# Decoder kernel, layer-normalising tails: VectorE's instructions of neighbouring tiles interleaved, and TensorE's transposes placed behind all output products

**Trace summary.** The page is one execution under the profiler, slowest core; times in us unless marked ns, Lnnn a source line. Parts: engine busy times, 40 slices in busy tenths (PEclk is TensorE's granted clock), DMA queues, the critical chain, the costliest instruction groups (busy, mean ns, idle before and its releaser), DMA issues. The chain is left out here.

```text
span 4106.3 us, 48913 instructions
## 1 busy us (share of the span) xinstructions
PE 3326.1 (81%) x18369; PEld 2148.7 (52%) x18369; DVE 2006.9 (49%) x4645; ACT 1238.4 (30%) x2331; POOL 427.5 (10%) x413
## 2 busy tenths in 40 slices
PE   4878789678869967886996788699496888888888
PEld 2465555436555543655554365555395555454555
DVE  3664446466454646645554564555211535344343
ACT  1413226151322524132252413235131323222132
POOL 1010101111010111001010100101102001010100
PEclk9889899898989988898998889899698999898989
DMA  4000100200010020001002000100585020201101
GB/s 171 6 8 16 76 20 1 90 13 13 22 66 11 1 90 13 13 22 66 11 1 89 13 13 22 66 11 1 206 304 201 1 87 9 87 8 53 43 27 66
DMA packets 53212, 209.29 MB, mean 51 GB/s; under 512 B 4976, under 2 KB 37616, under 8 KB 41328
## 3 DMA queue, kind: packets, MB, share of 16 engines
q1 hardware_dynamic: 48128, 198.85, 13.0%
q0 software_dynamic: 1536, 4.20, 0.3%
q10 hardware_dynamic: 3312, 3.02, 0.2%
HBM read 186.89 MB, written 19.16 MB: 50 GB/s over the span
## 5 line engine op out<-in xcount | busy, mean ns | idle before, releaser
L785 DVE TENSOR_REDUCE nmax<-psum 128x1 f32<-128x512 f32 (+3 forms) x768 | 391.4, 551 | 157.4 <-PE psum L659 124.2
L307 POOL TENSOR_TENSOR rstd<-rstd,consts 128x1 f32<-128x1 f32 x160 | 88.2, 551 | 2204.6 <-DVE rstd L281 2204.6
L880 ACT ACTIVATE probs_odd<-psum 128x1024 f32<-128x1024 f32 x192 | 155.7, 811 | 271.7 <-PE psum L687 189.3
L108 PE MATMUL psum<-select 128*128 128x512 f32 x520 | 192.0, 502 | 49.8 <-PEq L120 49.8
L654 PE MATMUL psum<-ks,qs 64*128 64x512 f32 (+3 forms) x768 | 174.0, 447 | 61.8 <-DVE nmax L785 60.2
L329 ACT ACTIVATE xc<-psum 128x256 f32<-128x256 f32 x144 | 55.4, 385 | 543.6 <-PE psum L314 543.6
L1726 ACT ACTIVATE exps<-exps,nmax 128x512 f32<-128x512 f32 x256 | 183.3, 716 | 71.4 <-DVE nmax L1672 70.9
L1672 DVE CUSTOM_DVE_ANT_0 exps<-psum,mrows 128x512 f32<-128x512 f32 x256 | 166.1, 689 | 67.7 <-PE psum L1619 64.6
L880 ACT ACTIVATE probs_even<-psum 128x1024 f32<-128x1024 f32 x192 | 153.8, 811 | 111.2 <-PE psum L687 74.7
L654 PEld LDWEIGHTS psum<-ks,qs 64*128 64x128 f32 x768 | 75.1, 188 | 201.1 <-DVE nmax L785 120.8
L682 PE MATMUL psum<-qs,ks 64*128 64x512 f32 (+3 forms) x768 | 165.2, 422 | 6.8 <-ACT ks L846 5.9
(11 more groups left out here) (395 smaller groups left out, 6987.3 us busy)
## 6 DMA issues: line engine op xcount, KB each, us to landing
arena<-in_w SPq DMA_DIRECT2D x23, 1028.0 KB, 7.7
arena<-in_w SPq DMA_DIRECT2D x23, 1024.0 KB, 7.9
arena<-in_pack_L_ffn SPq DMA_DIRECT2D x4, 5184.5 KB, 15.0
arena<-in_pack_L_xattn SPq DMA_DIRECT2D x4, 4744.0 KB, 14.8
arena<-in_pack_L_ffn SPq DMA_DIRECT2D x4, 4120.0 KB, 12.3
arena<-in_pack_L_attn SPq DMA_DIRECT2D x5, 2432.0 KB, 9.0
arena<-in_pack_L_attn SPq DMA_DIRECT2D x9, 1280.0 KB, 5.7
arena<-ternary SPq DMA_DIRECT2D x4, 2056.0 KB, 7.7
```

Of the source, the lines that this page charges most:

```text
L108: pe.matmul(self.psum[:, bank, :], self.select[:, 0, :], self.select[:, 0:BANK // P, :], start=True, stop=True)
L785: dve.tensor_reduce(nmax[:, p, qt, n % 2:n % 2 + 1], net.psum[:, bank_of(s), 0:w], AX.X, ALU.max, negate=True).then_inc(row_read, 1)
L880: act.activation(probs(n)[:, :, lo:T], net.psum[:, first:first + 2, lo:T], ACT.Exp, scale=scale).then_inc(probs_done, 1)
```

**Starting point.**

- median of 3 runs: 4096.31 us
- the profiled execution: its time: 4108.26 us
- its span, first to last instruction: 4106.3 us
- TensorE (PE) busy, share of the span: 3326.1 us, 81%
- VectorE (DVE) busy: 2006.9 us, 49%
- ScalarE (ACT) busy: 1238.4 us, 30%
- GpSimd (POOL) busy: 427.5 us, 10%
- mean granted TensorE clock: 0.891 of 2.4 GHz

**Reference program.**

```python
def _layernorm(x, axis=-1, eps=1e-05):
    m = jnp.mean(x, axis=axis, keepdims=True)
    v = jnp.var(x, axis=axis, keepdims=True)
    return (x - m) / jnp.sqrt(v + eps)
...
    x = x + _L0_attn_ref(_layernorm(x, axis=-1), L0_attn_w_q, L0_attn_w_k, L0_attn_w_v)
    x = x + _L0_xattn_ref(ctx_1024, ctx_1024, _layernorm(x, axis=-1), ...
...
    x = x + _L3_ffn_ref(_layernorm(x, axis=-1), ...
```

**Modification.** The steps of a tile are the same; where they stand changes.

- VectorE: `measure` is cut into `statistics`, `aggregate` and `guard`, and the new `behind_tile` issues, behind the add of tile t: BN_AGGR of tile t - 1, BN_STATS of tile t, the guard of tile t - 1 and the normalisation of tile t - 2. Behind the last add it finishes the last two tiles. All four functions use it. Low part 0 stands ahead of the last normalisation, the other three behind it.
- TensorE: in `add_output` and `wide_attention` all four turns now stand behind all output products (`turn_rest(norm, pe, 0)`), as they did in the other two functions. So the turns of tiles 0 and 1 get warm-ups too: 24 tails have two more pairs.

```diff
+def behind_tile(norm, dve, t, added):
+
+    if t:
+        aggregate(norm, dve, t - 1)
+    statistics(norm, dve, t, added)
+    if t:
+        guard(norm, dve, t - 1)
+    if t >= 2:
+        normalise(norm, dve, t - 2)
+    if t == NT - 1:
+        aggregate(norm, dve, t)
+        guard(norm, dve, t)
+        normalise(norm, dve, t - 1)
+        if norm.parts:
+            low_part(norm, dve, 0)
+        normalise(norm, dve, t)
+        if norm.parts:
+            for i in range(1, NT):
+                low_part(norm, dve, i)
...
                     weigh(t)
-                    if norm is not None and t >= 2:
-                        turn_tile(norm, pe, t - 2)
                 if norm is not None:
-                    turn_rest(norm, pe, NT - 2)
+                    turn_rest(norm, pe, 0)
...
                     if norm is not None:
-                        measure(norm, dve, t, tile_done)
-                        normalise(norm, dve, t) if t < NT - 1 else finish_norm(norm, dve)
+                        behind_tile(norm, dve, t, tile_done)
...
-                    if t:
-                        normalise(norm, dve, t - 1)
-                    measure(norm, dve, t, added)
-                finish_norm(norm, dve)
+                    behind_tile(norm, dve, t, added)
...
-                if t >= 2:
-                    turn_tile(norm, pe, t - 2)
-            turn_rest(norm, pe, NT - 2)
+            turn_rest(norm, pe, 0)
```

More of the change, by code:

```diff
@@ L270, in wait_weights, with statistics, aggregate, guard @@
     sp.wait_ge(*norm.need)
-def measure(norm, dve, t, added):
-    net = norm.net
+def statistics(norm, dve, t, added):
     dve.wait_ge(added, t + 1)
-    dve.bn_stats(net.stats[:, t, :], norm.x[:, t, :]).then_inc(norm.stats_done, 1)
+    dve.bn_stats(norm.net.stats[:, t, :], norm.x[:, t, :]).then_inc(norm.stats_done, 1)
+def aggregate(norm, dve, t):
     dve.wait_ge(norm.stats_done, t + 1)
-    dve.bn_aggr(net.mv[:, t, :], net.stats[:, t, :]).then_inc(norm.mv_done, 1)
+    dve.bn_aggr(norm.net.mv[:, t, :], norm.net.stats[:, t, :]).then_inc(norm.mv_done, 1)
+def guard(norm, dve, t):
     dve.wait_ge(norm.mv_done, t + 1)
-    dve.tensor_scalar(net.rstd[:, t:t + 1], net.mv[:, t, 1:2], LN_EPS, None, ALU.add).then_inc(norm.guarded, 1)
+    dve.tensor_scalar(norm.net.rstd[:, t:t + 1], norm.net.mv[:, t, 1:2], LN_EPS, None, ALU.add).then_inc(norm.guarded, 1)
 def normalise(norm, dve, t):
```

**Effect.** Change in run time: -2.4%.

The kernel got faster: 4003.42 us (median of 4 runs, 3995.56 to 4006.74) against 4096.48 for the kernel before on the same chip (4 runs, 4092.72 to 4099.26). The ratio is 0.9758, with a 95% interval of 0.974 to 0.9776. By the medians that is 93 us, where 70 had been forecast.

The account below looks back on a forecast made before the run. Tails were taken as bound by the order of VectorE's list, in some only at their end. Terms -35.2, -13.4, -11.7, -8.4, -2.2 and +1.2 sum to -69.7 us, taking the median 4096.3 to 4026.6; range 4000 to 4054.

Parts of the forecast that it names:

- The prices: VectorE holding times without a wait behind: add or normalisation 0.33 to 0.34 us, statistics 0.35, BN_AGGR 0.10.
- rival C: Neighbouring VectorE instructions don't overlap and a wait costs nothing: half the gain in softmax tails, 4061 us; chance 0.06.
- Rival E: Roots take longer with VectorE busier, every normalisation waits as before, tails don't shorten: 4096 us; chance 0.03.
- B: Clock low in softmax and division tails, a warm-up pair and turn taking 1.38 us: 24 us lost, 4050; chance 0.11.
- D: Half clock in all tails, TensorE needing 5.2 us from the products' end to the last turn: 4115 us; chance 0.03.
- Two terms of the sum: Tail changes: L1_ffn's four tails -2.2 us in all; L0_ffn's and L2_xattn's eight +0.15 each, +1.2 in all.
- rival A: Clock rises behind the tails, at about 21 stage starts, up to 1.8 us each: all 3989 us, half 4008; chance 0.13.

Follow-up runs that it names:

- the two experiments that move it alone: Kernel before with four warm-ups a turn instead of two: 4070.16 us; kernel after without warm-ups in its tails: 4032.21 us.

**Why the prediction was right in its mechanism and too small.**

**The tails: right.** Measured as the forecast was, from the first add to the last turn, the 40 tails got 66.4 us shorter, of 69.7 forecast; to the end of the last copy 71.8, as the last turns and copies come at full clock too. By kind, for one tail: softmax and division tails -2.1 to -2.2 (-2.2), L1_xattn -3.42 (-3.4), L0_attn -2.90 to -2.95 (-2.9), L3_xattn -2.25 (-2.1). In L0_attn the copies for tiles 2 and 3 stand 0.86 and 0.92 us behind the adds (0.87 and 0.94 forecast), and in L3_xattn VectorE's adds now wait for p @ v.

**The prices: right, with BN_AGGR.** A BN_AGGR with nothing waiting behind it held VectorE for 184.96 - 184.85 = 0.11 us; 0.10 had been taken between 0 and 0.22. An add started 0.08 before the end of the statistics ahead of it (184.18 + 0.43 against 184.53). So rival C fell. The Trainium skill's page "VectorE: DVE Perf Modes", section "The DRAIN you can't avoid", says that the next operation waits for an empty pipeline, but that one that isn't held back starts earlier, for which it points to the section "Two Vector instructions with no wait between them"; the rows agree with the exception. The prediction had weighed only the first half of it. Rival E fell with the 6.5 us of waits for roots (17 had been forecast), though the roots of tiles 1 and 2 did get slower (0.65 us instead of 0.55), B and D with last turns of 0.38 us in all 40 tails.

**Two terms of the sum: small.** L1_ffn was to gain 0.6 and L0_ffn and L2_xattn to lose 0.15. L1_ffn's tail came out at -0.41 in the first sequence and +0.1 to +0.2 in the others: the first add now falls into the stretch in which its products still run at half clock, and the second one comes 2.70 us behind it instead of 2.27. L0_ffn and L2_xattn lost 0.27, a turn with its pair taking 0.74 to 0.86 there instead of 0.69. Together 3 us.

**The step that failed** is in "How the numbers follow": the forecast was the tails' sum alone, with the stages behind the tails left as they were, and rival A, the clock that rises behind the tails, had a chance of 0.13. The runs show that it was no alternative to the forecast but a second term of the same sum. All 21 stage starts that had been counted as low have a granted clock of 1.00 in the first 10 us now, but one with 0.96. What changed between the tails is worth 21 us by the medians of the change itself, 28 and 29 in the two experiments that move it alone; rival A had up to 38 for all starts. So its mechanism and its upper bound were right and the chance was wrong. Its count was not exact: four starts that it had left out rose too, those behind L1_xattn (over 10 us from the first matmul they had 0.69 to 0.79 and have 0.84 to 0.86). The time, 4003.42, lies inside the range only because that took in half of A (4008), and outside the forecast's own 4012 to 4042.

The argument that was held against A, that the idle switch between blocks stays, is the point at which it went wrong. The switch did stay, 0.73 us before and after. The rows at hand already spoke for A: the last turns of L0_xattn and L1_xattn, behind gaps of 0.91 and 1.00, took 0.59 and 0.69 where others took 0.44. The clock had fallen inside the tail, ahead of the switch. The Trainium skill's page "TensorE: Matmul & The Clock Gate", section "HAM oscillation — how this bites in real kernels", which the prediction weighed, tells of idle gaps between bursts of matmuls; the trace agrees, and here the gaps behind which the clock fell were short (0.92 and 0.91 in L2_attn's tail).

What stays open is the size per stage. In the profiled pair the stages behind L2_attn gain 1.8 to 2.0 us each and those behind L1_attn 1.5 to 1.7 (the first one 3.1), much as rival A had them (1.8); those behind L3_attn gain none, though their clock rose as well. A stage's time also differs between equal executions of it: L0_xattn's took 96.4 to 103.1 us in the four sequences of the kernel before. So what all stages between the tails gain together is measured; the share of the 21 starts, or of a single one, isn't.

**What to carry to other kernels.**

When a change closes gaps of TensorE at the end of a stage, price the next stage's start too: look in the trace whether its first matmuls run at half clock now, and whether the gaps that go are those behind which the clock fell; then the two gains are one sum, not rivals. Price such a start by a chance: equal gaps left the clock up or down here. Cheap matmuls of no use in the remaining gaps brought as much as 28 us here without any other change, but those that ended 2.96 us ahead of the work that was to profit brought next to nothing. And reorder both ends of a dependency together: an order that makes results come later in bulk costs time wherever a consumer still stands between other work in its queue.

**What the runs showed of the hardware that was not expected.**

- In L2_attn's tail before, gaps ahead of the turns of 0.92, 0.91 and 0.34 us, with a switch of 0.73 behind them, ended in a stage start at 1.2 GHz; with 0.44 ahead of each of the last two turns and the same switch, the stage started at 2.4 GHz. Gaps alone do not settle it: with the turns alone moved, the first sequence's L2_attn tail had gaps of 0.92, 0.91 and 0.91 us and the same switch, and its next stage started at 2.4 GHz (the first four matmuls in 1.96 us), while those of the other three sequences had a granted clock of 0.83 in their first 10 us.
- 14 warm-ups that ended 2.96 us ahead of a stage did not spare it the half clock: its half-clock stretch was 2.9 us long, and 3.1 without them.
- The root on GpSimd takes 599 ns on average after the change where it took 551 before. It is the roots of tiles 1 and 2 alone (554 and 549 to about 650; tiles 0 and 3 stay at 545 to 553), and it goes with VectorE's order: the kernels with the order alone and without warm-ups have it (599 and 598), those with the turns alone and with four warm-ups and the old order don't (551 and 549). Which of VectorE's instructions beside it does it was not tried.
